# A triangular inverse of 32 rows split in two of 16 and joined by products on TensorE, with another order of all engines

**Profile.** The page is one execution under the profiler, slowest core; times in us unless marked ns, Lnnn a source line. Parts: engine busy times, 40 slices in busy tenths (PEclk is TensorE's granted clock), DMA queues, the critical chain, the costliest instruction groups (busy, mean ns, idle before and its releaser), DMA issues.

```text
span 681.2 us, 20921 instructions; the slowest of 8 cores (666.5 to 681.2 us)
## 1 busy us (share of the span) xinstructions
PE 616.3 (90%) x8578; PEld 521.8 (77%) x8578; DVE 540.6 (79%) x1229; ACT 446.0 (65%) x971; POOL 372.0 (55%) x678
## 2 busy tenths in 40 slices
PE   9998684778999999999999998999989998999998
PEld 8776563566887788778978886888778876878897
DVE  2656999779789999999999999999984695882442
ACT  3237975687758886887789689958882264526262
POOL 2020336885678568857886787688757833300000
PEclk9997686778889999999999999999985796899999
DMA  7711130131100310131021103000300013000000
GB/s 229 243 48 39 47 107 21 32 71 41 33 18 21 106 34 17 40 89 33 18 72 56 34 17 104 25 1 2 88 2 1 3 25 118 2 1 2 2 1 16
DMA packets 17664, 31.66 MB, mean 46 GB/s; under 512 B 1952, under 2 KB 6816, under 8 KB 17440
## 3 DMA queue, kind: packets, MB, share of 16 engines
q1 hardware_dynamic: 17568, 30.32, 15.3%
HBM read 30.05 MB, written 0.26 MB: 44 GB/s over the span
## 4 chain that ended last, share of the span: by engine, by line
PE 61%; DVE 17%; ACT 11%; POOL 5%; issue 4%; DVEq 0%; ACTq 0%; POOLq 0%
PE bank L768 50%; DVE acc L2034 5%; PE bank L205 4%; PE bank L644 3%; POOL LZ L2802 2%; PE bank L860 2%; ACT Ztf L1439 2%; ACT o L1440 2%; POOL LT L2799 2%; PE bank L869 2%; DVE LA L2183 2%; DVE o L2034 1%; DVE X L2031 1%; DVE Zc L2253 1%; ACT acc L1439 1%
## 5 line engine op out<-in xcount | busy, mean ns | idle before, releaser
L2034 DVE SCALAR_TENSOR_TENSOR acc<-bank,vc,acc 128x255 f32<-128x255 f32 (+2 forms) x432 | 176.0, 472 | 16.3 <-ACT acc L1439 16.2
L2799 POOL TENSOR_TENSOR LT<-LA,LZ 128x120 f32<-128x120 f32 (+26 forms) x217 | 102.8, 474 | 15.9
L2031 DVE TENSOR_TENSOR X<-KQ,Fl 128x640 f32<-128x640 f32 x128 | 110.0, 884 | 1.6 <-ACT Fl L1440 1.6
L2802 POOL TENSOR_TENSOR LZ<-LZ,LT 128x120 f32<-128x120 f32 (+26 forms) x217 | 100.7, 464 | 17.0
L768 PE MATMUL bank<-xT,WK 128*128 128x256 f32 x320 | 85.1, 416 | 11.4 <-DVE acc L2034 9.5
L1439 ACT ACTIVATE Us<-bank 128x128 f32<-128x128 f32 x128 | 34.6, 277 | 90.9 <-PE bank L768 89.6
L768 PEld LDWEIGHTS bank<-xT,WK 128*128 128x128 f32 x320 | 63.6, 208 | 26.6 <-issue 17.2
L768 PEld LDWEIGHTS bank<-X 128*32 128x32 f32 x4096 | 65.0, 115 | 22.6 <-issue 17.2
L768 PE MATMUL bank<-X 128*32 128x20 f32 (+3 forms) x4096 | 76.4, 209 | 6.2 <-issue 5.0
L2742 POOL TENSOR_TENSOR kdec<-KQ,Fe 128x256 f32<-128x256 f32 x64 | 54.6, 874 | 46.1 <-PE bank L869 42.0
L768 PE MATMUL bank<-xT,WV 128*128 128x256 f32 x256 | 67.9, 418 | 8.0 <-ACT sg L1440 3.7
(11 more groups left out here) (197 smaller groups left out, 1320.6 us busy)
## 6 DMA issues: line engine op xcount, KB each, us to landing
WK<-in_wk SPq DMA_DIRECT2D x40, 256.0 KB, 2.7
WV<-in_wv SPq DMA_DIRECT2D x32, 256.0 KB, 4.0
wu<-in_wu SPq DMA_DIRECT2D x8, 512.0 KB, 7.5
WO<-in_wo SPq DMA_DIRECT2D x8, 256.0 KB, 3.3
wdh<-in_wd SPq DMA_DIRECT2D x1, 1024.0 KB, 12.2
WF<-in_wf SPq DMA_DIRECT2D x8, 128.0 KB, 3.8
WG<-in_wg SPq DMA_DIRECT2D x8, 128.0 KB, 3.1
cs<-in_cst SPq DMA_DIRECT2D x1, 472.0 KB, 13.9
```

Source lines behind the costliest of these rows:

```text
L2031: return e.tensor_tensor(o, a, b, op)
L2034: return e.scalar_tensor_tensor(out=o, in0=a, scalar=sc, in1=b, op0=op0, op1=op1)
L2799: e.tensor_tensor(tmp, LA[:, j + 1:32, 8 * (j % R) + j // R].unsqueeze(2).broadcast_to([P, rr, cc]), LZ[:, j, 0:cc].unsqueeze(1).broadcast ...
L2802: e.tensor_tensor(LZ[:, j + 1:32, 0:cc], LZ[:, j + 1:32, 0:cc], tmp, SUB).then_inc(g_row, 1)
```

**Timings so far.**

- time, median of 3: 686.5 us (686.2 to 686.6)
- the profiled execution, its time: 683.1 us
- its span (slowest core; 666.5 to 681.2 over the cores): 681.2 us
- busy on that core: TensorE, VectorE, ScalarE, GpSimd: 90%, 79%, 65%, 55%
- granted TensorE clock, mean of each core: 0.913 to 0.959
- chain that ended last: TensorE, VectorE, ScalarE, GpSimd: 61%, 17%, 11%, 5%

**Task.**

```python
def _mkda_chunk_step(S, inp):
    qg, kg, vg, Gg, bg = inp
    ...
    w = bg[..., None] * kg
    Mi = [jnp.einsum('bhtsd,bhsmd->bhtsm', kg[:, :, :, i, :][:, :, :, None, :] * Dts, w) for i in range(Rr)]
    M = jnp.stack(Mi, axis=3).reshape(b, h, C * Rr, C * Rr)
    M = jnp.tril(M, k=-1)
    kexp = kg * jnp.exp(Gg)[:, :, :, None, :]
    rhs = (vg - jnp.einsum('bhtid,bhdv->bhtiv', kexp, S)).reshape(b, h, C * Rr, dv)
    u = jax.scipy.linalg.solve_triangular(M, rhs, lower=True, unit_diagonal=True)
    ...
    S_new = jnp.exp(glast)[..., None] * S + jnp.einsum('bhtid,bhtiv->bhdv', kdec, u)
    return (S_new, o)
```

**Change tried.** A diagonal matrix of 32 rows is now taken as four tokens' rows above and four tokens' rows below. Both triangles of 16 rows are inverted at once, the first on one half of the partitions and the second on the other (`take` and `choose` bring them there), in 15 steps of two instructions. The block below the diagonal comes from two groups of 64 products each on TensorE (`join`), with a copy by ScalarE between them. `Ztc` is therefore transposed twice, and ScalarE gets three more kinds of copies (`edge`, `spread`, `joined`). The 53 products in the drain whose result nothing reads (`warm(2)`) are gone, and one such for each turn of the loop. The lists of all engines are in another order; shown are the parts with new work and a piece of TensorE's list.

```diff
@@ -415,14 +418,17 @@
         qn = sb("qn", [P, 2, 512])
         At = sb("At", [P, 2, 16, 32])
         Y4 = sb("Y4", [P, 8, 64])
-        LAt = sb("LA", [P, 8 * 129])
-        LA = LAt[:, 0:1024].rearrange("p (r c) -> p r c", c=32)
+        LAt = sb("LA", [P, 4 * 129])
+        LA = LAt[:, 0:512].rearrange("p (r c) -> p r c", c=32)
         LD = LAt[:, :].rearrange("p (t x) -> p t x", x=129)[:, :, 0:121:40]
-        Cn = sb("Cn", [P, 8, R])
-        kn = sb("kn", [P, R, 8])
+        Cn = sb("Cn", [P, 4, R])
+        kn = sb("kn", [P, R, 2, 4])
         knT = sb("knT", [P, 2, 32])
-        LZ = sb("LZ", [P, 32, 16])
-        LT = sb("LT", [P, 160])
+        LZ = sb("LZ", [P, 16, 16])
+        LT = sb("LT", [P, 64])
+        E2 = sb("E2", [P, 16, R, 8])
+        Tz = sb("Tz", [P, 16, 16])
+        LZf = sb("LZf", [P, 16, R, 2, 4])
         sg = sb("sg", [P, 2, 512])
         egl = sb("egl", [P, 3, 16])
         Ztf = sb("Ztf", [P, 16, P])
...
+            def join(s, k):
+
+                if not 0 <= s < NS:
+                    return
+                if k == 0:
+                    w.wait_ge(v_Zc, every(s, UNFOLDS))
+                    w.wait_ge(a_E2, every(s, 1))
+                    w.wait_ge(a_Z, every(s - 1, 2))
+                    w.wait_ge(a_Y4, every(s - 1, 2))
+                else:
+                    w.wait_ge(v_Ztc, nth(s, 2, 0))
+                    w.wait_ge(a_T, every(s, 1))
+                for n in range(16):
+                    for g in range(4):
+                        q, col = half(g), slice(256 * k + 16 * n, 256 * k + 16 * n + 16)
+                        if k == 0:
+                            ins = mm(bank[4][q, col], E2[q, n].rearrange("p i t -> p (i t)"),
+                                     Zc[q, n, 0:32].rearrange("p (i h t) -> p i h t", h=2, t=4)[:, :, 0, :])
+                        else:
+                            ins = mm(bank[4][q, col], Ztc[q, n, :], Tz[q, n, :])
+                ins.then_inc(p_join, 1)
+
...
+            def edge(s):
+
+                if not 0 <= s < NS:
+                    return
+                w.wait_ge(v_Pd, every(s, 16))
+                w.wait_ge(p_join, nth(s - 1, 2, 0))
+                act(E2[:, :, :, 4:8], Pd[:, :, 0:R, 4:8], ACT.Copy).then_inc(a_E2, 1)
+
+            def spread(s, h):
+
+                if not 0 <= s < NS:
+                    return
+                w.wait_ge(g_row, every(s, 30))
+                w.wait_ge(v_Zc, every(s - 1, UNFOLDS))
+                act(LZf[:, :, :, h, :], LZ[:, :, :].rearrange("p (t i) c -> p c i t", i=R), ACT.Copy,
+                    scale=half_c[h]).then_inc(a_LZ, 1)
+
+            def joined(s):
+
+                if not 0 <= s < NS:
+                    return
+                w.wait_ge(p_join, nth(s, 2, 0))
+                act(Tz[:, :, :].rearrange("p n c -> p (n c)"), bank[4][:, 0:256], ACT.Copy, scale=-1.0).then_inc(a_T, 1)
+
             def place(s, g):
                 if not 0 <= s < NS:
                     return
                 q = half(g)
-                w.wait_ge(v_Ztc, every(s, 1))
+                w.wait_ge(v_Ztc, every(s, 2))
                 if s == NS - 1:
                     w.wait_ge(g_zlast, 1)
                 else:
...
@@ -2179,18 +2259,27 @@
                 if not 0 <= s < NS:
                     return
                 w.wait_ge(v_Pd, every(s, 16))
-                w.wait_ge(g_row, every(s - 1, 62))
-                e.transpose(LA[:, :, :].rearrange("p (t i) c -> p i t c", i=R),
-                            Pd[:, :, 0:R, :].rearrange("p n i t -> p (i t) n").unsqueeze(2)
-                            .broadcast_to([P, 32, 2, 16])).then_inc(v_in, 1)
+                w.wait_ge(g_row, every(s - 1, 30))
+                for i in range(R):
+                    e.transpose(LA[:, i:16:R, :],
+                                Pd[:, :, i, :].rearrange("p n (h t) -> p t h n", h=2)).then_inc(v_in, 1)
+
+            def choose(s):
+
+                if not 0 <= s < NS:
+                    return
+                w.wait_ge(v_in, every(s, TAKES))
+                la = LA[:, :, :].rearrange("p r (m h t) -> p (r m) h t", h=2, t=4)
+                e.copy_predicated(la[:, :, 0, :], half_c[1].bitcast(U32).unsqueeze(2).broadcast_to([P, 64, 4]),
+                                  la[:, :, 1, :]).then_inc(v_sel, 1)
 
             def norm(s, k):
                 if not 0 <= s < NS:
                     return
-                beta = LB[:, :, s, :]
+                beta = LB[:, 0:4, s, :]
                 if k == 0:
-                    w.wait_ge(v_in, every(s, 1))
-                    w.wait_ge(g_init, every(s - 1, 5))
+                    w.wait_ge(v_sel, every(s, 1))
+                    w.wait_ge(g_init, every(s - 1, 2))
                     w.wait_ge(v_LA, every(s - 1, 1))
                     e.tensor_scalar(Cn[:, :, :], LD, 1e-24, None, MAX).then_inc(v_n2, 1)
                 elif k == 1:
@@ -2199,65 +2288,79 @@
...
             def weigh(s):
                 if not 0 <= s < NS:
                     return
                 w.wait_ge(v_Cn, every(s, 2))
-                la = LA[:, :, :].rearrange("p (t i) c -> p t i c", i=R)
-                tt(la, la, Cn[:, :, :].unsqueeze(3).broadcast_to([P, 8, R, 32]), MUL).then_inc(v_LA, 1)
+                la = LA[:, :, :].rearrange("p r (m h t) -> p r m h t", h=2, t=4)[:, :, :, 0, :]
+                cn = Cn[:, :, :].rearrange("p t i -> p (t i)").unsqueeze(2).unsqueeze(3)
+                tt(la, la, cn.broadcast_to([P, 16, R, 4]), MUL).then_inc(v_LA, 1)
 
             def begin(s):
                 if not 0 <= s < NS:
                     return
                 w.wait_ge(v_Cn, every(s, 2))
-                w.wait_ge(v_Zc, every(s - 1, 2))
+                w.wait_ge(a_LZ, every(s - 1, 2))
                 e.memset(LZ[:, :, :], 0.0).then_inc(g_init, 1)
-                w.wait_ge(g_init, nth(s, 5, 0))
-                flat = LZ[:, :, :].rearrange("p r c -> p (r c)")
-                for k in range(2):
-                    for hf in range(2):
-                        a = 32 * hf + 17 * k
-                        e.tensor_scalar(flat[:, a:a + 463:66], Cn[:, :, 2 * hf + k], half_c[hf], None,
-                                        MUL).then_inc(g_init, 1)
+                w.wait_ge(g_init, nth(s, 2, 0))
+                e.tensor_copy(LZ[:, :, :].rearrange("p r c -> p (r c)")[:, 0:256:17],
+                              Cn[:, :, :].rearrange("p t i -> p (t i)")).then_inc(g_init, 1)
 
             def row(s, j):
 
-                w.wait_ge(g_init, every(s, 5))
+                w.wait_ge(g_init, every(s, 2))
                 w.wait_ge(v_LA, every(s, 1))
-                rr, cc = 31 - j, 2 * (j // 4) + min(j % 4 + 1, 2)
+                rr, cc = 15 - j, j + 1
                 tmp = LT[:, 0:rr * cc].rearrange("p (r c) -> p r c", r=rr)
-                w.wait_ge(g_row, nth(s, 62, 2 * j - 1))
-                tt(tmp, LA[:, j + 1:32, 8 * (j % R) + j // R].unsqueeze(2).broadcast_to([P, rr, cc]),
+                w.wait_ge(g_row, nth(s, 30, 2 * j - 1))
+                tt(tmp, LA[:, j + 1:16, 8 * (j % R) + j // R].unsqueeze(2).broadcast_to([P, rr, cc]),
                    LZ[:, j, 0:cc].unsqueeze(1).broadcast_to([P, rr, cc]), MUL).then_inc(g_row, 1)
-                w.wait_ge(g_row, nth(s, 62, 2 * j))
-                tt(LZ[:, j + 1:32, 0:cc], LZ[:, j + 1:32, 0:cc], tmp, SUB).then_inc(g_row, 1)
+                w.wait_ge(g_row, nth(s, 30, 2 * j))
+                tt(LZ[:, j + 1:16, 0:cc], LZ[:, j + 1:16, 0:cc], tmp, SUB).then_inc(g_row, 1)
 
             def lengths(s):
                 if not 0 <= s < NS:
                     return
                 w.wait_ge(a_kn, every(s, 2))
                 w.wait_ge(v_Rs, every(s - 2, 14))
-                e.transpose(knT[:, s % 2, :], kn[:, :, :].rearrange("p i t -> p (i t)")).then_inc(v_knT, 1)
-
-            def unfold(s, k):
-                if not 0 <= s < NS:
-                    return
-                w.wait_ge(g_row, every(s, 62))
+                e.transpose(knT[:, s % 2, :], kn[:, :, :, :].rearrange("p i h t -> p (i h t)")).then_inc(v_knT, 1)
+                w.wait_ge(v_knT, nth(s, 2, 0))
+                e.copy_predicated(knT[:, s % 2, 0:16], late_c.bitcast(U32).broadcast_to([P, 16]),
+                                  knT[:, s % 2, 16:32]).then_inc(v_knT, 1)
+
+            def unfold(s):
+                if not 0 <= s < NS:
+                    return
+                w.wait_ge(a_LZ, every(s, 2))
                 w.wait_ge(p_inv[2], every(s - 1, 2))
                 w.wait_ge(a_Zc, every(s - 1, 1))
                 w.wait_ge(a_W, every(s - 1, 6))
-                w.wait_ge(v_Ztc, every(s - 1, 1))
-                e.transpose(Zc[:, :, 0:32].rearrange("p n (h i t) -> p i t h n", h=2, i=2)[:, k],
-                            LZ[:, :, k:16:2].rearrange("p (t i) c -> p c i t", i=R)).then_inc(v_Zc, 1)
-
-            def turn(s):
-                if not 0 <= s < NS:
-                    return
```

(336 more changed lines are left out.)

1167 lines of the change are left out of this document (520 added, 647 removed), and 30 rows, old and new, of the table b.

**Estimate beforehand.** TensorE was taken to set the pace mid-kernel, with VectorE as busy, and GpSimd's rows to carry the fill's chain. Terms -12 -3 -5 +11 = -9 us, and perhaps 3 more from the order, took 686.5 to 675 us; range 658 to 694.

**Outcome.** New time over old: 1.0499, so slower.

| | before | after |
|---|---|---|
| time, median | 686.4 us (681.8 to 686.6) | 720.6 us (714.3 to 721.2) |
| ratio to before, 95% interval | | 1.0499 (1.0453 to 1.0544) |
| mean span of the 8 cores in the profile | 672.4 us | 712.1 us |
| span of the slowest core | 681.2 us | 718.9 us |
| granted TensorE clock, by core | 0.913 to 0.959 | 0.865 to 0.915 |

A forecast was written before the change was run, and what follows sets the result against it.

The forecast's parts named there:

- The row steps shrink from 29 to 11 us a pair: GpSimd's rows of the inverse: 31 steps become 15 of at most 64 elements, from 29 to about 11 us a pair.
- That saves 12 us in the fill: In the fill, shorter GpSimd rows take 18 us off the chain; 12 counted, as VectorE is busy with its own work.
- The rows' share of the chain: From 60 to 165 us, GpSimd's rows of the first inverse are 28% of the chain of waits, some 30 us.
- Half of the last inverse goes, 7 us, and the join takes 4 back: Last inverse on VectorE, 594 to 609 us: half goes, some 7 us, less 4 for the join, so 3 us saved.
- The 53 idle products in the drain are worth 5 us: In the drain, removing 53 idle TensorE products of 0.3 us each, 16 us together, saves 5 us.
- The prediction's strongest case for a slower kernel: TensorE pays all 22 us, VectorE hides the fill's saving, the drain loses clock: about 696 us; chance of slower 0.21.
- The join's products are 22 us of TensorE, 11 of them paid: 128 small products a pair at 22 ns each: 2.8 us a pair, 22 in all, of which 11 lengthen the kernel.
- The slack of 4 us in 75: Mid-kernel, TensorE has 4 us free in 75, so two thirds of the join's products count, on six pairs: 11 us.
- The new order gives 3 us: The new order of the engines' lists can fill some gaps and gives perhaps 3 us more.

**Why the prediction was wrong.**

The forecast was 675 us, faster; measured were 720.6 us, 5.0% slower. **The main cause is the join's own products on TensorE, the engine that sets the pace.** With 15 of 16 of them taken out the kernel ran at 1.023 of the time before instead of 1.050: they cost 18 us of the 34, give or take 8. With the idle products back in both kernels the same step, 1.050 to 1.026, is 17 us. The profiled spans, averaged over the cores, give 29 and 13 us for these two pairs. The other half has several smaller causes.

Point by point:

- *The row steps shrink from 29 to 11 us a pair.* Right: 203.5 us of GpSimd for seven pairs became 79.8, so 11.4 a pair.
- *That saves 12 us in the fill.* This step failed: it saves 4. With short rows alone in the old order the first output product came 4 us earlier at the same granted clock (214.0 to 210.1 us on cores at the higher clock in the fill, 221.9 to 218.1 on those at the lower), and the kernel took 0.995 (0.988 to 1.002) of the time. The rows were the chain for some 30 us, but from 110 to 150 us VectorE was busy 34 of the 40 us and ScalarE nearly 30; with the rows gone, VectorE's convolutions are the chain at once. The rows' share of the chain was read as a price, when it was the last of two chains of nearly the same length.
- *Half of the last inverse goes, 7 us, and the join takes 4 back.* Half right: short rows alone shortened the part behind the sixth output from 127.5 to 122.8 us, 5 and not 7. Of the stretch from 594 to 609 us only 43% of the chain was rows of the inverse, 6.4 us. Taking the join's products out of the change shortened that part by 4.2 us, so that next to nothing is left of the 3 us.
- *The 53 idle products in the drain are worth 5 us.* Wrong in sign. Without them TensorE ran at a granted clock of 0.50 to 0.58 from 640 to 680 us, although busy 39 of those 40 us; with them back it was 1.00, and the part behind the sixth output took 128.0 us instead of 136.1. The prediction's strongest case for a slower kernel had named this loss. The ratio of the slowest core (1.050 both ways) does not show it; the mean span of the cores over the executions does (1.038 of before with them, 1.053 without). Their busy time was also taken too low: each product is two records, and the 53 are busy 19 us and not 16.
- *The join's products are 22 us of TensorE, 11 of them paid.* The 22 came out (21.7 busy), by two errors that cancel: 22 ns was the price of a record and not of a product, and a product of the join costs half of the wider one that it was taken from. The 11 did not: the products cost some 18. The slack of 4 us in 75 took next to nothing up. At full clock a stage went from 64.8 to 68.0 us, and taking the products out gave 1.7 of those back; in the fill it gave 8 us at the same clock (13 with the idle products in both kernels). The stalls put down to issue, up to 3.3 us in the fill on the slowest core, are part of that.
- *The rest of the join was left out of the sum.* ScalarE has 2.3 us of new copies a pair (the two masked ones take 0.74 us each), VectorE a second transpose of 0.7 us and three predicated copies of 0.2 to 0.6. At full clock the new order's stages took 65.0 us with short rows and nothing of the join, and 66.3 with all of the join but its products. So this work costs 1.3 us a stage; which piece of it was not shown.
- *The new order gives 3 us.* Not seen: 65.0 against 64.8 us a stage, and 2 to 3 us more in the fill. The orders could not be swapped as they stand: with the split's calls put into the old lists the kernel took 1.141 of the time, and the new lists with the old inverse 1.195. The first of these places the calls in one way only, so that it does not show that the split needs a new order.

The lower clock goes with the change too. In the first four stages it was 1.00 on all cores before, and after it was lower in 21 of the 32, with falls to 0.50; most of these (20 of 26) came within 8 us of a wait of over 1 us put down to issue. A stage at full clock took 68.0 us, the mean of all 70.5, so this is 2.5 us a stage. The join's products are not its only source: with 15 of 16 of them out the clock was below 1.00 in 15 of 32 stages, in both kernels without them, and with nothing of the join in the new order in 11. With short rows in the old order it was so in 3. Moving the joins away from other small products cut the waits for issue by 7.7 us, but a wait for ScalarE's gate of 11.1 us came in their place, and it was no faster (1.057, 1.0485 to 1.0658). So the stalls and the falls of the clock are part of the loss that can't be priced alone from these runs.

**What to carry to other kernels.**

Here work moved from an engine with slack to the one that sets the pace was paid nearly in full, although that one showed a few per cent of idle time. Ask for the price on the pacing engine first, and for the whole chain of copies and transposes that the move brings, not for the products alone. A long piece of the chain on one engine is worth only the distance to the next chain beside it: look at how busy the other engines are in that stretch, and try the cheap version (the same lists with less work, the result ignored) before building the rest. Products whose result nothing reads may be what holds the clock in a thin stretch. Compare stretches of two profiles at the same granted clock: a mean over the cores hid 4 us here.

**What the runs showed of the hardware.**

- TensorE waited for nothing that the profile shows in the midst of runs of short products. Behind 128 records of 32x16, each with its weight load, and 30 more, there is such a wait of 2.33 us; over the span they grew from 5.0 to 23.8 us with 1,930 more records. The queue of instructions moved 83 blocks of 16 KB instead of 68. By the Trainium skill (Runtime: NRT & Kernel Launch, "Instruction fetch mechanics"), instructions come in blocks of 16 KiB, 256 each, and the cost of a block's edge is mostly hidden. The trace agrees on the size: 3,715 more instructions and 15 more blocks. Whether the stalls are the fetch was not shown, and the count of blocks alone does not explain them: with 15 of 16 of the join's products out it is 68 again, and the waits are 12.2 us.
- A busy TensorE can be at half clock. From 640 to 680 us it was busy 39 of 40 us at 0.50 to 0.58 (so mostly at 1.2 GHz), with small blocks and with groups of two to four records of 32 or 128 columns; with 53 products of 128x128 by 128 strewn into the drain it was at 1.00 (2.4 GHz).
- Cores of one die can have different clocks in the same stretch of the same kernel: from 150 to 200 us of the kernel before, 0.81 on cores 6 and 7 and 0.93 to 1.00 on the six others, with fills of 221.9 and 214.0 us.
- 2,048 records of 32x32 by 16, four matrices side by side, were busy 10.6 ns each, though one lasts 177 ns at least.
